# Gated cross-attention and a mixture of experts on one core: attention's batches without a loop, another order of first loads and steps, other barriers

## The chip, the core and the metric

The kernel runs on one core of a Trainium2 chip. A core has five engines with programs of their own: TensorE (PE in the profile, its weight loads PEld), VectorE (DVE), ScalarE (ACT), GpSimd (POOL) and SyncE (SP), which issues most of the DMA transfers. They wait for each other through semaphores. The metric is the device time of one execution in microseconds, lower is better. All times below are microseconds from the start of the profiled span, unless said otherwise.

## What is computed

```python
def xattn(q_in, kv_in, mask, Wq, Wk, Wv, Wo):     # 16 batches of 512 tokens, width 512
    q = einsum('bsi,ihd->bshd', q_in, Wq)          # 16 query heads of 32
    k = einsum('bsi,ihd->bshd', kv_in, Wk)         # 4 key heads
    v = einsum('bsi,ihd->bshd', kv_in, Wv)
    q_g = q.reshape(b, s, KVH, G, HD).sum(axis=3)  # the 4 query heads of a group are added
    ...
    attn = softmax(where(mask, scores, -inf) / HD ** 0.5)
    out = einsum('bhsa,bhad->bhsd', attn, v)
    return out.reshape(b, s, KVH * HD) @ Wo

def moe(x, gate_w, gate_b, w1, b1, w2, b2):       # 8192 tokens, 8 experts, top 2, 1280 places each
    ...                                            # ranks by cumsum, x gathered by expert
    h = relu(einsum('ecd,edh->ech', xin, w1) + b1)
    out = einsum('ech,ehd->ecd', h, w2) + b2
    ...                                            # weighed, scattered and added by token

x = x + tanh(g_xattn[0]) * xattn(layernorm(x), ctx_1024, mask, Wq, Wk, Wv, Wo)
x = x + tanh(g_ffn[0]) * moe(layernorm(x), gate_w, gate_b, w1, b1, w2, b2)
```

## The kernel before, in words

There are two phases, each a block of the language in which every engine has its own program. At a block's end stands a barrier of all engines; before it each engine has a DRAIN instruction.

**The attention phase** (lines 72 to 910) goes through the 16 batches, 512 tokens each. A batch is cut into 16 units (four blocks of 128 query rows by four heads), and every engine's program is written by its `emit(b, ...)` over 16 slots, one for each unit, with steps of four batches in flight: the loads and projections of batch b + 1 (`nxt`), the softmax of batch b (`main`), and the output, the second layer norm and the routing of batches b - 1 and b - 2. Tables of slots (`A_AT`, `A_OUT`, `T_...`) say in which slot a step stands. `bodies` (line 306) calls `emit` for b = -1 (nothing but the first projections), 0 and 1, then a loop of five rounds with two batches each (2 to 11), then batches 12 to 15 and two more that finish. In the loop counts are registers, and `since` adds a semaphore step behind a wait.

A block of query rows goes: scores on PE (line 829, s_ps), mask added and row extreme on DVE (line 650, the first instruction of a batch by which the stretches below are cut), exponential on ACT (575), turned by PE (767), moved out by ACT and DVE (583, 679). Projections go through the two banks of a_ps; `ring_free` orders their users.

What stands ahead of batch 0: SP loads context, wk, x, wq (into the buffer of mask_bias), wv, and, when GpSimd's constants are set, mask_u8, wo, gate_w, gate_b and the two gates g_raw (`rest_in`). x of batch 1 is loaded into x_sb once batch 0's x is normalised (383), batch 2's once batch 1's is (384). PE turns xn (four chunks), then the context with q's products between, then k and v. DVE takes x's statistics (629), adds up wq by groups (613), takes the statistics of batch 1's x, scales wo by the gate's tanh (621) and turns the mask into a bias (622). ACT's tanh (548) waits for all of `rest_in` and stands ahead of the move of kT. GpSimd computes constants, writes the initial slot table (446, 10,240 entries of 8 bytes) and normalises x (448 to 466). In batch 0 SP also issues 20 transfers of zeros (379, 380).

**The expert phase** (lines 913 to 1270) has a loop over experts; each weight tile is loaded into `staged`, split into a high part by ACT (1125) and a low part by DVE (1171), and every product is three matmuls (67 to 69). Gathered rows are turned by PE (1222), copied by ACT (1119) and DVE (1165). Before the first product: GpSimd writes an identity (1065), SP loads the slots (`take`), the first weight tiles and the bias rows b1; GpSimd gathers four row tiles (1079); PE turns the bias first (1212), ACT moves it (1114), and only then come the rows.

## Time and profile before

| | us |
|---|---|
| median of 3 runs (lowest to highest) | 2572.46 (2569.65 to 2573.05) |
| the profiled execution | 2574.93 |
| its span, first to last instruction | 2573.0 |
| busy in it: PE | 2450.8 (95%) |
| ACT | 1042.6 (41%) |
| DVE | 939.9 (37%) |
| POOL | 569.2 (22%) |

Busy shares are means over phases with different limits: attention and the seam are the first 750 us or so, the experts the rest. A stretch of the profile is read by what its engines wait for. In a row of the timeline the bracket at the end is the time that the engine stood idle before the instruction, and what ended it; "issue" there is time in which the engine waited for nothing that the profile shows. The granted clock (PEclk) is a share of TensorE's full clock of 2.4 GHz.

### The profile page before, as it was taken

The page shows a single profiled execution, that of the slowest core. Times are in us where ns is not written, and L with a number is a line of the kernel's source. Part 1 is how long each engine was busy: PE and PEld are TensorE (multiplying, and loading weights), DVE is VectorE, ACT ScalarE, POOL GpSimd, SP SyncE. Part 2 cuts the span into 40 slices and gives each one's busy share as a digit, 9 for nine tenths or more (in the row PEclk, how much of TensorE's full clock was granted, in tenths as well). Part 3 has the DMA queues.
Part 4 walks back from the last instruction along what each step waited for, and adds up shares of the span by engine and source line. Part 5 has one row for each costly group of instructions (what it writes and reads, how often), then busy time and mean ns, then how long its engine had stood idle before and what let it go on. Part 6 is the DMA issues. An engine that isn't in the chain of part 4 may idle for free.

```text
span 2573.0 us, 39808 instructions
## 1 busy us (share of the span) xinstructions
PE 2450.8 (95%) x13377; PEld 2002.5 (78%) x13377; DVE 939.9 (37%) x2102; ACT 1042.6 (41%) x2019; POOL 569.2 (22%) x872
## 2 busy tenths in 40 slices
PE   4999989999749999999999999999999999999998
PEld 3666556666438998898889889888988988898897
DVE  3676657666523132124123312411331241133111
ACT  2666556566424343234234323423432352243222
POOL 2354545464530111110011111001111101110000
PEclk8999989999869999999999999999999999999999
DMA  8444434343233133114113311421331142132101
GB/s 182 164 129 127 135 103 144 115 143 103 88 97 106 32 100 83 25 40 118 41 29 102 84 25 32 122 45 29 94 92 25 24 129 46 29 94 71 17 10 15
DMA packets 181057, 205.13 MB, mean 80 GB/s; under 512 B 36593, under 2 KB 103953, under 8 KB 180881
## 3 DMA queue, kind: packets, MB, share of 16 engines
q1 hardware_dynamic: 158688, 160.72, 20.9%
q0 software_dynamic: 22192, 42.15, 9.2%
q8 instruction: 100, 1.64, 0.3%
q14 instruction: 77, 0.62, 0.1%
HBM read 142.86 MB, written 59.98 MB: 79 GB/s over the span
## 4 chain that ended last, share of the span: by engine, by line
PE 70%; DMA 0%; issue 0%; DVE 0%; ACT 0%; POOL 0%; SPq 0%; POOLq 0%; DVEq 0%; ACTq 0%
PE h_ps L67 12%; PE h_ps L69 12%; PE h_ps L68 11%; PE y_ps L69 11%; PE y_ps L68 11%; PE y_ps L67 11%; PE t_ps L1222 1%; DMA b_rows<-in_b 0%; POOL out_rows L1104 0%; POOLq L914 0%; ACT y_sb L1132 0%; DVE xT_lo L1165 0%; DVE w_lo L1171 0%; SPq L1034 0%; SPq L1036 0%
## 5 line engine op out<-in xcount | busy, mean ns | idle before, releaser
L1148 ACT ACTIVATE h<-h_ps,b1T 128x384 f32<-128x384 f32 (+1 forms) x384 | 236.9, 617 | 1169.1 <-PE h_ps L69 1169.1
L1196 DVE TENSOR_TENSOR h_lo<-h,h_hi 128x384 fp32r<-128x384 f32 (+1 forms) x384 | 232.1, 604 | 1283.2 <-ACT h_hi L1149 1283.2
L67 PE MATMUL h_ps<-xT_hi,w_lo 128*128 128x384 f32 (+1 forms) x1536 | 546.1, 356 | 3.6 <-issue 2.1
L69 PE MATMUL h_ps<-xT_hi,w_hi 128*128 128x384 f32 (+1 forms) x1536 | 546.1, 356 | 0.0
L68 PE MATMUL h_ps<-xT_lo,w_hi 128*128 128x384 f32 (+1 forms) x1536 | 544.4, 354 | 0.0
L67 PE MATMUL y_ps<-w_hi,h_lo 128*128 128x512 f32 x1280 | 505.4, 395 | 0.0
L69 PE MATMUL y_ps<-w_hi,h_hi 128*128 128x512 f32 x1280 | 503.5, 393 | 0.0
L68 PE MATMUL y_ps<-w_lo,h_hi 128*128 128x512 f32 x1280 | 502.4, 393 | 0.0
L1104 POOL DMA_INDIRECT out_rows<-y_sb,give x80 | 131.6, 1645 | 883.0 <-ACT y_sb L1132 865.9
L67 PEld LDWEIGHTS h_ps<-xT_hi,w_lo 128*128 128x128 f32 x1536 | 289.4, 188 | 37.0 <-issue 6.1
L68 PEld LDWEIGHTS h_ps<-xT_lo,w_hi 128*128 128x128 f32 x1536 | 289.1, 188 | 30.7
L69 PEld LDWEIGHTS h_ps<-xT_hi,w_hi 128*128 128x128 f32 x1536 | 288.9, 188 | 20.2
L69 PEld LDWEIGHTS y_ps<-w_hi,h_hi 128*128 128x128 f32 x1280 | 240.3, 188 | 51.4
L68 PEld LDWEIGHTS y_ps<-w_lo,h_hi 128*128 128x128 f32 x1280 | 240.7, 188 | 42.9
L67 PEld LDWEIGHTS y_ps<-w_hi,h_lo 128*128 128x128 f32 x1280 | 240.8, 188 | 42.4
L1073 POOL DMA_INDIRECT x_rows<-xn_table,take x76 | 76.0, 1001 | 730.4 <-PE t_ps L1222 699.0
L1149 ACT ACTIVATE h_hi<-h_ps,b1T 128x384 fp32r<-128x384 f32 (+1 forms) x384 | 234.0, 609 | 0.0
L575 ACT ACTIVATE probs<-probs,row_min 128x512 f32<-128x512 f32 x256 | 181.7, 711 | 102.6 <-DVE row_min L650 102.6
L650 DVE CUSTOM_DVE_ANT_0 probs<-s_ps,mask_bias 128x512 f32<-128x512 f32 x256 | 161.5, 687 | 122.2 <-PE s_ps L829 95.4
L1171 DVE TENSOR_TENSOR w_lo<-staged,w_hi 128x1024 fp32r<-128x1024 f32 x128 | 156.8, 1226 | 70.9 <-ACT w_hi L1125 70.0
L767 PE MATMUL s_ps<-ident,probs 128*128 128x128 f32 x1024 | 139.1, 280 | 8.9 <-ACT probs L575 8.7
L767 PEld LDWEIGHTS s_ps<-ident,probs 128*128 128x128 f32 x1024 | 121.4, 147 | 29.9 <-ACT probs L575 19.5
(120 smaller groups left out, 2320.9 us busy)
## 6 DMA issues: line engine op xcount, KB each, us to landing
staged<-in_w SPq DMA_DIRECT2D x256, 256.0 KB, 2.9
ctx_sb<-in_ctx SPq DMA_DIRECT2D x16, 1024.0 KB, 5.5
x_sb<-in_x SPq DMA_DIRECT2D x16, 1024.0 KB
x_again<-in_x SPq DMA_DIRECT2D x64, 256.0 KB
out_rows<-x SPq DMA_DIRECT2D x64, 256.0 KB
xn_table<-xn SPq DMA_DIRECT2D x64, 256.0 KB, 2.3
out_rows<-zeros SPq DMA_DIRECT2D x10, 256.0 KB, 6.2
xn_table<-zeros SPq DMA_DIRECT2D x10, 256.0 KB, 6.2
```

The costliest lines, as they stand in the source:

```text
L67: nc.tensor.matmul(out, w_lo, x_hi, start=start, stop=False)
L68: nc.tensor.matmul(out, w_hi, x_lo, start=False, stop=False)
L69: return nc.tensor.matmul(out, w_hi, x_hi, start=False, stop=stop)
L575: nc.scalar.activation(probs[:, h], probs[:, h], ACT.Exp, bias=row_min[:, h], scale=-1.0, accum_out=row_sum[:, u:u + 1]).then_inc(exped, 1)
L650: nc.vector.tensor_tensor_reduce(probs[:, h], s_ps[:, h], mask_bias[:, q], -SCALE, 1e30, ALU.add, ALU.min, row_min[:, h]).then_inc(masked, 1)
L767: return nc.tensor.transpose(to, of, ident[:])
L1073: nc.gpsimd.indirect_dma_start(out=x_rows[:, t % 2], out_offset=None, in_=a["xn2_table"], in_offset=bass.IndirectOffsetOnAxis(ap=take[:, t ...
L1104: nc.gpsimd.indirect_dma_start(out=a["out"], out_offset=bass.IndirectOffsetOnAxis(ap=give[:, t0 + i, 0:1], axis=0), in_=y_sb[:, i], in_off ...
L1148: nc.scalar.activation(h[:, g % 2, 0:n], h_ps[:, g % 2, 0:n], ACT.Relu, bias=bias)
L1149: nc.scalar.activation(h_hi[:, g % 2, 0:n], h_ps[:, g % 2, 0:n], ACT.Relu, bias=bias)\
L1171: nc.vector.tensor_tensor(w_lo[:, f], staged[:, f % 2], w_hi[:, f].bitcast(F32), ALU.subtract)\
L1196: nc.vector.tensor_tensor(h_lo[:, g % 2, 0:n], h[:, g % 2, 0:n], h_hi[:, g % 2, 0:n].bitcast(F32), ALU.subtract).then_inc(h_lo_set, 1)
```

## The change

`bodies` writes batches 2 to 14 one after the other; no loop is left in the attention phase, and all counts are constants.

The first steps have an order of their own (`FIRST_STEPS`): context, k, x, q, v, all in slot 0 of the round b = -1. `count_at` gives the counts by it. ACT issues wk and mask_u8 itself, ahead of its work. SP loads context, x, wq, batch 1's x (into xn2, which is idle then; `x_of`), wv; batch 2's x and the five small loads follow when batch 0's x is normalised. The mask's conversion follows the sum of wq on DVE; tanh and wo move into batch 0 (slots 3 and 6), and PE waits for wo before the first output product.

Both blocks are opened with `no_gpsimd_drain=True`: GpSimd's DRAIN before the barrier is gone. In the expert phase the bias rows are turned behind the four row tiles and into a bank of h_ps, and the second weight tile is split ahead of the rows.

```diff
@@ bodies
-            with eng.Fori(0, 5) as i:
-                emit(i * 2 + 2, 0, True, True, True, True)
-                emit(i * 2 + 3, 1, True, True, True, True)
-            emit(BATCHES - 4, 0, True, True, True, True)
-            emit(BATCHES - 3, 1, True, True, True, True)
-            emit(BATCHES - 2, 0, True, True, True, True)
+            for b in range(2, BATCHES - 1):
+                emit(b, b % 2, True, True, True, True)
@@ the first steps
+        FIRST_STEPS = [("c", 0), ("c", 1), ("c", 2), ("c", 3), ("k", 0),
+                       ("x", 0), ("x", 1), ("x", 2), ("x", 3), ("q", 0), ("v", 0)]
+        def count_at(n, what, k):
+            return n * NA + (A_STEPS if n else FIRST_STEPS).index((what, k)) + 1
-        LOADS = 6
+        LOADS = 5
-        PREPARE_AT = {2: "q", 14: "rest"}
+        PREPARE_AT = {(-1, 2): "q", (-1, 3): "mask", (0, 6): "wo"}
+        def x_of(r):
+            return xn2 if r == 1 else x_sb
@@ the blocks (both)
-        block = ctx.enter_context(nc.Block())
+        block = ctx.enter_context(nc.Block(no_gpsimd_drain=True))
@@ sync
             sp.dma_start(ctx_sb[:], c_v[0]).then_inc(ctx_in, 16)
-            sp.dma_start(wk_raw[:], a["wk"].rearrange("(c p) h e -> p c (h e)", p=P)).then_inc(wk_in, 16)
             sp.dma_start(x_sb[:], x_v[0]).then_inc(x_in, 16)
...
+            sp.dma_start(xn2[:], x_v[1]).then_inc(x_early_in, 16)
...
-            for to, of in loads:
-                sp.dma_start(to, of).then_inc(rest_in, 16)
...
                         sp.wait_ge(xn_set, NT)
-                        sp.dma_start(x_sb[:], x_v[1]).then_inc(x_in, 16)
...
+                        sp.dma_start(x_sb[:], x_v[2]).then_inc(x_in, 16)
+                        for to, of in loads:
+                            sp.dma_start(to, of).then_inc(rest_in, 16)
@@ scalar
+            act.dma_start(wk_raw[:], a["wk"].rearrange("(c p) h e -> p c (h e)", p=P)).then_inc(wk_in, 16)
+            act.dma_start(mask_u8[:], a["mask"].rearrange("(t p) k -> p t k", p=P)).then_inc(mask_in, 16)
...
-                    if isinstance(b, int) and b < 0 and s == 13:
+                    if isinstance(b, int) and b == 0 and s == 3:
                         act.wait_ge(rest_in, 16 * LOADS)
                         nc.scalar.activation(g_tanh[:], g_raw[:], ACT.Tanh).then_inc(tanh_set, 1)
@@ tensor
+                    if b < 0 and s == 0:
+                        for what, k in FIRST_STEPS:
+                            if what in "kqv":
+                                pe.wait_ge(*{"k": (wk_in, 16), "q": (prepared, 1), "v": (wv_in, 16)}[what])
+                            for part in range(2 if what in "kq" else 1):
+                                prepare(n, what, k, part)
...
+                    if isinstance(b, int) and b == 0 and s == T_Y[0]:
+                        pe.wait_ge(gate_step, GD)
@@ expert phase: scalar (vector the same with w_low, x_low)
-            act.wait_ge(b1_turned, 1)
-            nc.scalar.activation(b1T[:], t_ps[:, 1, 0:P], ACT.Copy).then_inc(b1_set, 1)
...
             w_high(0, 0)
+            w_high(0, 1)
             for t in range(EARLY):
                 x_high(0, t)
-            for f in range(1, AHEAD):
+            act.wait_ge(b1_turned, 1)
+            nc.scalar.activation(b1T[:], h_ps[:, 1, 0:P], ACT.Copy).then_inc(b1_set, 1)
+            for f in range(2, AHEAD):
                 w_high(0, f)
@@ expert phase: tensor
-            pe.wait_ge(b1_in, 16)
-            nc.tensor.transpose(t_ps[:, 1, 0:P], b1_rows[:], ident[:]).then_inc(b1_turned, 1)
-            pe.wait_ge(b1_set, 1)
...
             for t in range(EARLY):
                 turn(0, t, early=True)
+            pe.wait_ge(b1_in, 16)
+            nc.tensor.transpose(h_ps[:, 1, 0:P], b1_rows[:], ident[:]).then_inc(b1_turned, 1)
+            pe.wait_ge(b1_set, 1)
```

PE's program from its beginning to the first scores (s_ps<-kT,qT), before; `ident` rows are turns, `xn` the normalised x, `ctx_sb` the context, wq_sum gives q, wk_raw k, wv_raw v:

```order
L767 MATMUL a_ps<-ident,xn 128x128 x16
L767 MATMUL a_ps<-ident,ctx_sb 128x128 x8
L796 MATMUL a_ps<-xT,wq_sum 128x512 x2
L767 MATMUL a_ps<-ident,ctx_sb 128x128 x4
L796 MATMUL a_ps<-xT,wq_sum 128x512 x2
L767 MATMUL a_ps<-ident,ctx_sb 128x128 x4
L796 MATMUL a_ps<-cT,wk_raw 128x512 x4
L773 MATMUL a_ps<-wv_raw,cT 128x128 x8
L829 MATMUL s_ps<-kT,qT 128x512 x4
```

and after:

```order
L782 MATMUL a_ps<-ident,ctx_sb 128x128 x16
L812 MATMUL a_ps<-cT,wk_raw 128x512 x4
L782 MATMUL a_ps<-ident,xn 128x128 x16
L812 MATMUL a_ps<-xT,wq_sum 128x512 x4
L788 MATMUL a_ps<-wv_raw,cT 128x128 x8
L847 MATMUL s_ps<-kT,qT 128x512 x4
```

The context's turns and k stand ahead of x's, and q and v between x and the first scores.

DVE's program ahead of the first mask add (the row with ISA), before; BN_STATS and BN_AGGR are the statistics of x, of batch 1 in these rows:

```order
L629 BN_STATS stats<-x_sb 128x6
L634 BN_AGGR mean_var<-stats 128x2
L621 TENSOR_SCALAR wo<-wo_raw,g_tanh 128x512
L622 TENSOR_SCALAR mask_bias<-mask_u 128x2048
L629 BN_STATS stats<-x_sb 128x6
L634 BN_AGGR mean_var<-stats 128x2
L650 ISA probs,row_min<-s_ps,mask_bias 128x512
```

and after, from the beginning (`xn` in the fifth row is the buffer xn2, whose number is left out):

```order
L644 BN_STATS stats<-x_sb 128x6 x4
L649 BN_AGGR mean_var<-stats 128x2 x4
L623 TENSOR_REDUCE wq_sum<-mask_bias 128x128 x4
L630 TENSOR_SCALAR mask_bias<-mask_u 128x2048
L644 BN_STATS stats<-xn 128x6
L649 BN_AGGR mean_var<-stats 128x2
```

The mask's conversion has moved ahead of the statistics of batch 1's x, and the scaling of wo has left this stretch.

SP's transfers up to the first zeros, before:

```order
L357 DMA ctx_sb<-in_ctx 128x4x512
L358 DMA wk_raw<-in_wk 128x4x128
L359 DMA x_sb<-in_x 128x4x512
L361 DMA mask_bias<-in_wq 128x4x512
L362 DMA wv_raw<-in_wv 128x4x128
L372 DMA mask_u<-in_mask 128x4x512
...
L372 DMA g_raw<-in_g_ffn 128x1
L383 DMA x_sb<-in_x 128x4x512
L390 DMA ctx_sb<-in_ctx 128x4x512
L387 DMA x_sb<-in_x 128x4x512
```

and after:

```order
L373 DMA ctx_sb<-in_ctx 128x4x512
L374 DMA x_sb<-in_x 128x4x512
L375 DMA mask_bias<-in_wq 128x4x512
L376 DMA xn<-in_x 128x4x512
L377 DMA wv_raw<-in_wv 128x4x128
L395 DMA x_sb<-in_x 128x4x512
L397 DMA g_raw<-in_g_xattn 128x1
...
L397 DMA gate_w<-in_gate_w 128x4x8
L403 DMA ctx_sb<-in_ctx 128x4x512
```

Batch 1's x is the fourth transfer, batch 2's the sixth, and the small loads follow it.

## Rows read from the trace of the kernel before

**Rows 1.** The page's chain of work that ended last, by line.

```profile
PE h_ps L67 12%; PE h_ps L69 12%; PE h_ps L68 11%; PE y_ps L69 11%; PE y_ps L68 11%; PE y_ps L67 11%; PE t_ps L1222 1%; DMA b_rows<-in_b 0%; POOL out_rows L1104 0%; POOLq L914 0%; ACT y_sb L1132 0%; DVE xT_lo L1165 0%; DVE w_lo L1171 0%; SPq L1034 0%; SPq L1036 0%
```

**Rows 2.** Stretches: length, busy PE, PEld, DVE, ACT, POOL, clock, DMA share, GB/s.

```profile
44.56:84.91 40.35, 33.88 (x215) 23.32 (x216) 21.60 (x58) 21.84 (x53) 9.89 (x19) 0.88 0.70 247
84.91:122.91 38.00, 37.25 (x286) 24.04 (x289) 24.38 (x65) 24.62 (x59) 13.33 (x26) 1.00 0.42 141
122.91:537.05 414.14, 390.48 (x2879) 258.42 (x2872) 281.62 (x890) 248.50 (x600) 216.72 (x426) 0.97 0.42 128
537.05:653.55 116.50, 114.23 (x865) 75.37 (x866) 80.75 (x259) 74.67 (x180) 61.59 (x123) 1.00 0.36 110
```

**Rows 3.** Waits (total, times, longest), the loop's branch on DVE, two of DVE's timeline.

```profile
DVE probs L650 <- issue: 26.8, 4, 7.6
...
L311 DVEq COMPARE_BRANCH x5: 55/63/63, 197.1 to 533.6; - x5
...
204.27 0.69 DVE L650 CUSTOM_DVE_ANT_0 probs<-s_ps,mask_bias 128x512 f32<-128x512 f32 x1 [6.72 <-issue]
...
575.89 0.69 DVE L650 CUSTOM_DVE_ANT_0 probs<-s_ps,mask_bias 128x512 f32<-128x512 f32 x1 [3.02 <-PE s_ps L829]
```

**Rows 4.** Timeline of the first 60 us: start, duration, engine, line, operation.

```profile
10.02 2.47 DVE L629 BATCH_NORM_STATS2 stats<-x_sb 128x6 f32<-128x512 f32 x4 [10.02 <-DMA x_sb<-in_x]
...
14.06 3.86 DVE L613 TENSOR_REDUCE wq_sum<-mask_bias 128x128 f32<-128x512 f32 x4 [1.28 <-DMA mask_bias<-in_wq]
...
18.12 3.74 PE L767 MATMUL a_ps<-ident,xn 128*128 128x128 f32 x16 [18.12 <-POOL xn L465]
...
28.86 3.67 PE L796 MATMUL a_ps<-cT,wk_raw 128*128 128x512 f32 x8 [0.79 <-issue]
...
35.38 0.20 ACT L548 ACTIVATE g_tanh<-g_raw 128x2 f32<-128x2 f32 x1 [6.62 <-DMA g_raw<-in_g_ffn]
...
36.22 2.94 PE L773 MATMUL a_ps<-wv_raw,cT 128*128 128x128 f32 x16 [3.69 <-ACT kT L566]
...
38.23 0.69 DVE L629 BATCH_NORM_STATS2 stats<-x_sb 128x6 f32<-128x512 f32 x1 [20.30 <-DMA x_sb<-in_x]
...
41.13 1.22 DVE L622 TENSOR_SCALAR mask_bias<-mask_u 128x2048 f32<-128x2048 uint8 x1
...
56.85 1.40 PE L829 MATMUL s_ps<-kT,qT 32*128 32x512 f32 x8 [4.38 <-DVE pT_sb L679]
```

**Rows 5.** DMA issues (KB, us to landing), and two stretches as in rows 2.

```profile
wv_raw<-in_wv SPq DMA_DIRECT2D x1, 256.0 KB, 20.5
...
8.00:10.00 2.00, 0.00 (x0) 0.00 (x0) 0.00 (x0) 0.00 (x0) 0.14 (x1) 1.00 1.05 390
14.00:16.00 2.00, 0.00 (x0) 0.00 (x0) 1.94 (x3) 0.00 (x0) 1.81 (x4) 1.00 1.27 13
```

**Rows 6.** The barrier between phases: GpSimd's DRAIN (ns, start), its next instruction.

```profile
L73 POOLq DRAIN x1: 7096/7096/7096, 731.1 to 731.1; - x1
...
738.45 0.20 POOL L1065 MEMSET ident<- 128x128 f32 x1 [8.65 <-POOLq L73]
```

**Rows 7.** The expert phase's first steps: timeline, and the gathers' landing (page).

```profile
y_sb<-xn_table,take POOLq DMA_INDIRECT x4, 3.9
...
745.22 0.94 POOL L1079 DMA_INDIRECT y_sb<-xn_table,take  x1 [0.30 <-issue]
...
749.18 1.94 PE L1222 MATMUL t_ps<-ident,y_sb 128*128 128x128 f32 x8 [0.93 <-DVE xT_lo L1165]
...
751.79 0.69 DVE L1165 TENSOR_TENSOR xT_lo<-t_ps,xT_hi 128x512 fp32r<-128x512 f32 x1 [0.16 <-ACT xT_hi L1119]
...
752.63 0.76 PE L67 MATMUL h_ps<-xT_hi,w_lo 128*128 128x512 f32 x1 [1.50 <-DVE xT_lo L1165]
```

**Rows 8.** The last barrier: DRAINs of GpSimd and SP, ns and start.

```profile
L914 POOLq DRAIN x1: 10152/10152/10152, 2562.6 to 2562.6; - x1
...
L914 SPq DRAIN x1: 7/7/7, 2571.1 to 2571.1; - x1
```

More of the change, by code:

```diff
@@ L281, in ring_free @@
             bank = RING[r][2]
+            if b < 0:
+                before = [step for step in FIRST_STEPS[:FIRST_STEPS.index((what, k))] if RING[ring_at(*step)][2] == bank]
+                if before:
+                    since(eng, a_hi, count_at(0, *before[-1]))
+                return
             while True:
@@ L297, in ring_free @@
             else:
[L298 removed]
+                since(eng, a_hi, count_at(seq, what, k))
         x_v = a["x"].rearrange("b (t p) d -> b p t d", p=P)
@@ L328, in leaves @@
         def leaves(slot, b, par, main, nxt):
+            if b < 0:
+                return [(A_STEPS.index(step), 0, 0) for step in FIRST_STEPS] if slot == 0 else []
+            if b == 0:
+                main = False
             return [(j, b + 1 - at // UNITS, par if at // UNITS else 1 - par) for j, at in enumerate(A_OUT)
@@ L845, in emit @@
                         v_tiles(ring_bank("late", 0), NT // 2).then_inc(late_made, 1)
-                    for what, k, part in A_AT.get(s, []) if nxt else []:
+                    for what, k, part in A_AT.get(s, []) if nxt and b >= 0 else []:
                         prepare(n, what, k, part)
```

73 lines of the change are left out of this document (33 added, 40 removed).

## Prediction

> **What bounds the kernel now.** I read the views from the outside in. First the chain of work that ended last, by line [rows 1]: some 68% of the span is the expert phase's products (the helper's lines 67 to 69, into h_ps and y_ps). From the first of them at 752.63 us [rows 7] to the end PE has no hole worth naming, and the diff leaves that loop as it is. So only what lies before 752.63 us and the last few microseconds behind the products can move.
>
> Then the table of busy time by stretch, cut where a batch of attention does its first mask add (L650 on DVE) [rows 2]. Batch 0 takes 40.35 us, batch 1 38.00, the ten batches of the loop (2 to 11) 414.14, and the three straight ones behind it (12 to 14) 116.50, which is 38.83 each. No engine is full in a batch; what is late in a straight one is the scores that DVE waits for, 3.02 us at 575.89 [rows 3]. At four of the loop's five ends it is something else: DVE stands before its first add for nothing that the profile shows ("issue"), 26.8 us in four times, 6.72 us at 204.27, just behind the loop's branch at 197.1 [rows 3].
>
> Third the start [rows 4, 5]: x lands at 10.02 and PE begins at 18.12, but the first mask add comes only at 44.56. Two waits do that. ACT stands 6.62 us for the last of the small loads (35.38) before it may move kT out, and DVE stands 20.30 us for batch 1's x (38.23) with the mask's conversion (41.13) queued behind it. Last the seam between the phases and the end: GpSimd's drain [rows 6, 8].
>
> **The change part by part.** The loop written out. The ten batches took 414.14 us; at the straight batches' 38.83 they take 388.3: **-25.8 us**. Their instructions are the same, in the same order, so the straight rows are the nearest there are, and they already contain the next thing that is late, the 3.02 us for the scores. Bounds: batch 1, which does less, ran at 38.00 (-34.1); if only the named wait went, less the 3.02 that takes its place, it is 26.8 - 4 x 3.02 = 14.7 (-14.7). I take the rows of whole batches, since a stall on DVE also holds ACT and PE, and the granted clock of the loop's stretch is 0.97 against 1.00 behind it [rows 2].
>
> Here a rule speaks against the gain. The row: a branch on DVE lasts 55 to 63 ns, and at 197.1 one is followed by an add at 204.27 that waited 6.72 us for no one [rows 3]. The Trainium skill (Advanced Engine Details and Errata, Control Flow Timing) gives a compare-and-branch some 108 ns; by that alone five loop ends cost half a microsecond, and the sum would be 25.3 us smaller. The trace agrees for the instruction and not for what follows it.
>
> The start. Of x, turned and multiplied: mask_u (256 KB) is now loaded ahead of or beside x, which at the 390 GB/s of the stretch from 8 to 10 us [rows 5] is 0.67 us. So x lands at 10.7, and the same steps (statistics, GpSimd's normalising) bring x's turns on PE to 18.79; they last 3.74, to 22.5. The context's turns and k now stand ahead of them on PE, between the context's landing and 18 us, when PE did nothing: free. Then q, priced as k (eight records, 3.67): 26.2; then v, 2.94: 29.1; then the scores and the first add, which followed the mask's end (42.35) by 2.2: **31.3, -13.3 us**. What must be there by then: the mask (wq at 14.06 + 0.67, its reduction 3.86, the conversion 1.22: 19.8, hidden by 9 us); wv before v, at 26.2; and x of batch 1, whose four statistics (some 3.2 us) stand ahead of the first add on DVE, by 28. These two are the open ones. wv landed 20.5 us after its issue, since from 12 us on the DMA engines were taken up and moved 13 GB/s [rows 5] (the slot table's 10,240 entries of 8 bytes, with wv and the mask beside them); now batch 1's x, 1 MB, comes through that stretch ahead of wv. The trace has no large load there. At the full rate 1 MB is 2.7 us, so wv at 24.1 + 2.7 = 26.8, within a microsecond of when v wants it, and x a little earlier; at worst both land when the last small load did, at 35.4, and the first add is at 38.6 (-6). If x came at 10.02 it is -14. I take the middle one, as the 1 MB loads of the first 12 us did run at that rate.
>
> Batch 0. PE stood 4.38 us at 56.85 for DVE's copies [rows 4], which in DVE's program stand behind the statistics of batch 2's x, and that x could be loaded only when batch 1's had been normalised in the same buffer. It is now issued some 19 us in, right after batch 0's normalising, as x_sb is free then (batch 1's x lies in xn2). So 40.35 - 4.4 = 36.0, and a little for the clock, 0.88 against 1.00 in batch 1 [rows 2]: 35.5, **-4.8 us**. New is ACT's wait for the five small loads, now in batch 0's slot 3, some 7 us behind the first add, at 38; behind it are queued two xT moves and the next four exponentials, for which PE and DVE wait. The loads were done by 35.4; now they follow a 1 MB load: some 38. PE's wait for wo at slot 11 is far behind that. Context 1 comes behind them, before it is wanted at slot 6. Bounds 0 to -6.
>
> The seam. GpSimd's DRAIN begins at 731.1, when the wait for its last scatter is over, and lasts 7.10 us; its next instruction starts at 738.45, and so do the other engines, which have nothing left to do by then [rows 6]. Without it the barrier's own steps, some 0.2 us, are left: **-7.1 us** (bound 0, if what the drain waits for holds GpSimd's next instructions as well).
>
> The expert phase's start. What gates is the fourth gather: issued at 745.22, landing 3.9 later (749.1), then its turn (half of 1.94), ACT's copy (0.6), DVE's subtraction (0.69) and some 0.2 between them: 751.6 against 752.63, **-1.0 us**. The stall that goes is that of the bias's load, which held the first turn; the bias is now turned behind the four rows, during the last ACT and DVE steps (0.45 on PE, 0.3 on ACT), and so hidden. The second weight tile is split before the rows on ACT and DVE, which stand idle then. Bounds 0 to -1.3.
>
> The end. GpSimd's drain ends at 2572.8, SP's wait for the scatters at 2571.1 [rows 8]: **-1.7 us**. Where the drain's work is done anyway behind the span it could cost up to 7.1 - 1.7 = 5.4. The Trainium skill (Runtime: NRT & Kernel Launch, The ~15µs preamble/postamble breakdown) has a barrier of all engines behind every kernel; by that the 1.7 us may be kept from the measured time, and the sum be that much smaller. No row here shows it.
>
> Sum: 25.8 + 13.3 + 4.8 + 7.1 + 1.0 + 1.7 = 53.7. The profiled execution took 2574.93 us, 2573.0 of it span; that leaves 2521.2. It lay 2.5 above the median of the runs shown (2572.46), so the median to expect is **2518.8, say 2519 us**.
>
> **The rivals.** A, the loads come late. Batch 1's x or wv is caught in the slow stretch, or the small loads hold ACT in batch 0: the start and batch 0 then give 8 instead of 18.1: 2529 us. For it: the 20.5 us of wv; against: x, on which the chain to q hangs, passes before that stretch, and what comes behind it has some 14 us.
>
> B, the drain's time comes back. GpSimd's next instruction (the identity of the expert phase) waits as long as the drain did: 7.1 and 1.7 stay, 2527.5 us. For it: the scatters had all landed before the drain began, so the rows don't show what it waits for. Against: nothing of the kernel's own is under way then either, so the 7.10 us look like the instruction's own.
>
> C, the loop's excess is not the branch's. By the rule named above, the straight batches would keep some 2.5 us each: 2544 us. Against: the batches behind the loop are built by the same code and don't have it.
>
> D, slower. Code that isn't looped must be brought in too. If DVE met the same hole (6.72, less the 3.02 that it waits anyway: 3.7 us) on straight code as well, the 53.7 us are eaten from 15 holes on; two in each of the ten batches are 74 us, and the time is some 2592. Against: batches 12 to 14 are straight already, at 38.83 three times over, without one such wait.
>
> **How the numbers follow.** The forecast as worked out has 0.73, A 0.13, B 0.08, C 0.04, D 0.02. The forecast's own spread (start -6 to -14, batch 0, the loop between -25 and -34) is some 2510 to 2526. The range reaches on to A and B, 2529 and 2527.5, with a little for the median's own scatter (2569.65 to 2573.05): 2510 to 2531; C, D and the ends of A are left out. A measurement of this kernel can tell some 0.2% from no change, 5 us. All cases but D are faster by more: faster 0.97, same 0.01, slower 0.02.
>
> **What would show it.** In the profile after: DVE's "issue" wait before L650's successor gone, and ten batches at 38.8 each; the first mask add near 31, batch 0 near 35.5 and no DVE wait for x in it; GpSimd's first instruction of the expert phase less than 1 us behind the landing of the last scatter; the first product some 13.5 us behind that (21.7 before). It is wrong if ACT or DVE wait for a DMA between 25 and 45 us, if a straight batch takes over 40 us, or if GpSimd's memset behind the seam starts late.

## The result and the profile after

The changed kernel takes 2542.22 us (median of 4 runs, 2540.41 to 2545.34) against 2572.76 for the kernel before, measured beside it: a ratio of 0.988, 95% interval 0.9867 to 0.9892. It is faster by 30.5 us, not by 53.7; the predicted 2519, and its range to 2531, are missed. The profiled execution took 2545.34 us, 2543.6 of it span, 29.4 less than the span before.

The view of stretches of the changed kernel, cut at the first mask add (now L665) of batches 0, 1, 2, 12 and 15, answers [rows 2] (columns as there):

```profile
43.56:80.00 36.44, 33.36 (x215) 22.53 (x216) 21.80 (x58) 22.01 (x54) 10.42 (x19) 0.91 0.72 258
80.00:117.50 37.50, 36.75 (x277) 23.78 (x278) 24.39 (x64) 24.63 (x59) 12.83 (x25) 1.00 0.42 141
117.50:513.58 396.08, 382.70 (x2881) 251.58 (x2882) 279.62 (x891) 248.57 (x600) 217.30 (x427) 0.99 0.43 134
513.58:630.08 116.50, 114.23 (x865) 75.32 (x865) 80.78 (x260) 74.66 (x180) 61.58 (x123) 1.00 0.35 110
```

Each stretch set against the prediction's terms:

| | predicted us | first profile us |
|---|---|---|
| start to the first mask add (44.56 before, 43.56 now) | -13.3 | -1.0 |
| batch 0 | -4.8 | -3.9 |
| batch 1 | 0 | -0.5 |
| ten batches, loop written out | -25.8 | -18.1 |
| batches 12 to 14 | 0 | 0 |
| batch 15's first mask add to the first expert product (99.08, now 92.61) | -8.1 | -6.5 |
| from there to the end | -1.7 | +0.5 |
| sum | -53.7 | -29.5 |

Two rows carry the miss. The first is the start; the timeline of the changed kernel there, to be read against [rows 4]:

```profile
27.93 3.79 DVE L623 TENSOR_REDUCE wq_sum<-mask_bias 128x128 f32<-128x512 f32 x4 [14.36 <-DMA mask_bias<-in_wq]
...
31.78 5.73 PE L812 MATMUL a_ps<-xT,wq_sum 128*128 128x512 f32 x8 [9.24 <-DVE wq_sum L623]
...
39.59 0.69 DVE L644 BATCH_NORM_STATS2 stats<-xn 128x6 f32<-128x512 f32 x1 [6.51 <-DMA xn<-in_x]
...
40.37 2.05 PE L788 MATMUL a_ps<-wv_raw,cT 128*128 128x128 f32 x16 [2.86 <-DMA wv_raw<-in_wv]
...
43.56 0.69 DVE L665 CUSTOM_DVE_ANT_0 probs<-s_ps,mask_bias 128x512 f32<-128x512 f32 x1 [0.68 <-PE s_ps L847]
...
19.27 12.40 SPq L397 DMA_DIRECT2D g_raw<-in_g_xattn  x1
```

wq's reduction, which began at 14.06 before, now waits for wq's load until 27.93; q waits for it 9.24 us on PE, and behind it batch 1's x and wv come one after the other, at 39.59 and 40.37. It is these two that set the first add: q's products were done at 37.51, and PE then stood another 2.86 us for wv. SP itself stands 12.40 us in one small load's issue. The steps on PE and DVE did change places as planned; the data came late.

The second is the ten batches. Nine of them take 38.83 us each, batch 8 takes 46.58. GpSimd's and PE's timelines there:

```profile
341.07 0.98 POOL L546 DMA_INDIRECT slot_table<-info,slot_i  x1 [0.30 <-issue]
348.44 0.99 POOL L546 DMA_INDIRECT slot_table<-info,slot_i  x1 [6.39 <-issue]
...
356.27 0.69 PE L782 MATMUL y_ps<-ident,inv_wide 128*128 128x128 f32 x2 [5.84 <-POOL inv_wide L492]
```

Between the 42nd and the 43rd of the 128 scatters into the slot table GpSimd stands 6.39 us for nothing named; its next copy (inv_wide) comes late, and PE waits for that. The kernel before has the same stall at the same scatter. The row was in its trace, and the prediction hadn't read it:

```profile
364.57 0.99 POOL L532 DMA_INDIRECT slot_table<-info,slot_i  x1 [7.60 <-issue]
```

### The profile page after: what moved, and what is told of

The parts are those of the page before. It is cut to its first block, busy times and chain, and to the rows that moved or that the text cites. A ratio compares the mean times of both kernels' runs of the same rounds, so it can differ in the third digit from the quotient of the medians.

```text
span 2543.6 us, 37668 instructions
## 1 busy us (share of the span) xinstructions
PE 2444.5 (96%) x13377; PEld 1993.8 (78%) x13377; DVE 937.9 (37%) x2102; ACT 1043.0 (41%) x2019; POOL 570.3 (22%) x872
## 4 chain that ended last, share of the span: by engine, by line
PE 71%; DMA 0%; POOL 0%; issue 0%; ACT 0%; DVE 0%; DVEq 0%; ACTq 0%
PE h_ps L67 12%; PE h_ps L69 12%; PE h_ps L68 12%; PE y_ps L69 12%; PE y_ps L68 12%; PE y_ps L67 11%; PE t_ps L1237 1%; DMA y_sb<-xn_table,take 0%; POOL out_rows L1122 0%; POOL y_sb L1097 0%; DMA take<-slot_table 0%; ACT y_sb L1147 0%; DVE y_sb L1201 0%; DVE xT_lo L1183 0%; ACT xT_hi L1134 0%
## 5 line engine op out<-in xcount | busy, mean ns | idle before, releaser
L665 DVE CUSTOM_DVE_ANT_0 probs<-s_ps,mask_bias 128x512 f32<-128x512 f32 x256 | 161.5, 687 | 111.1 <-PE s_ps L847 111.1
L1140 ACT ACTIVATE w_hi<-staged 128x1024 fp32r<-128x1024 f32 x128 | 135.8, 1061 | 22.6 <-DMA staged<-in_w 22.4
L546 POOL DMA_INDIRECT slot_table<-info,slot_i x128 | 126.6, 989 | 66.2 <-issue 40.4
```

What stands on the lines that cost most here:

```text
L546: nc.gpsimd.indirect_dma_start(out=a["slot_table"], out_offset=bass.IndirectOffsetOnAxis(ap=slot_i[:, k, t:t + 1], axis=0), in_=info[:, k, ...
L665: nc.vector.tensor_tensor_reduce(probs[:, h], s_ps[:, h], mask_bias[:, q], -SCALE, 1e30, ALU.add, ALU.min, row_min[:, h]).then_inc(masked, 1)
L1140: nc.scalar.activation(w_hi[:, f], staged[:, f % 2], ACT.Copy).then_inc(w_hi_set, 1)
```

## The experiments

Every time below stands beside the kernel before on the same chip; from chip to chip that one took 2573.5 to 2578.2 us. Batches, first adds and products are read from each run's timeline.

### The loop written out, and nothing else

```diff
 (before)
-            with eng.Fori(0, 5) as i:
-                emit(i * 2 + 2, 0, True, True, True, True)
...
+            for b in range(2, BATCHES - 1):
+                emit(b, b % 2, True, True, True, True)
```

> The kernel before, with attention's batches written out and nothing else changed. In the kernel before, one of the ten loop batches (the ninth, 48.07 us) held a GpSimd stall of 7.60 us at the 43rd of the 128 indirect scatters into the slot table, and the changed kernel, without a loop, has a stall of 6.39 us at the same 43rd scatter. Theory 1 (this stall is not the loop's, it counts descriptors): the stall stays at the 43rd scatter, nine of the ten batches take 38.8 us, the one with the stall 46 to 48, and the gain is 25.8 - 8 = 17.8 us, some 2554.7 us. Theory 2 (the prediction's: all of the excess is the loop's): ten batches at 38.8, gain 25.8, some 2546.7 us. Theory 3 (straight code has holes of its own, from being brought in): stalls on PE, ACT or DVE at other places than the 43rd scatter, gain under 15 us, over 2557 us.

Measured: 2583.15 us against 2578.22, ratio 1.0023 (1.0011 to 1.0035). No gain at all. Yet the ten batches did what theory 1 says: 396.42 us, nine at 38.83, and GpSimd's stall of 7.20 us again at the 43rd scatter. Batch 15's first add came 19.9 us earlier than before. All of it was lost again in the expert phase, from the first product to the last 1834.4 us instead of 1807.9. Its loop's end on PE in this run:

```profile
1183.11 0.49 PE L67 MATMUL h_ps<-xT_hi,w_lo 128*128 128x512 f32 x1
1186.33 0.79 PE L68 MATMUL h_ps<-xT_lo,w_hi 128*128 128x512 f32 x1 [2.72 <-issue]
1186.92 0.63 PE L69 MATMUL h_ps<-xT_hi,w_hi 128*128 128x512 f32 x1
...
1186.00:1190.00 4.00, 3.67 (x10) 2.97 (x11) 0.00 (x0) 0.00 (x0) 0.00 (x0) 0.59 0.41 129
```

One product behind the loop's branch PE stands 2.72 us for nothing named, and the products after it take 0.63 us instead of 0.39: the granted clock of the next 4 us is 0.59 (the last row), mostly the lower of its two levels, 1.2 GHz, after PE had stood still. The view of waits of the expert phase has this in one line, here for before_straight:

```profile
PE h_ps L68 <- issue: 13.8, 5, 3.0
```

The diff doesn't touch that loop. What it moved is the loop's address: PE's program ahead of it became longer. PE's code comes in pieces of 16,384 bytes, on the page of before_straight this queue (packets, MB, share of 16 engines):

```profile
q8 instruction: 119, 1.95, 0.3%
```

By the trace's records of single transfers one piece came at 1180.38, just behind the branch, and the next only at 1184.10. (In the next run, straight_shift, where PE doesn't stand still there, the same two come at 1181.47 and 1182.50.)

### The experts' loop moved by 17 instructions, and moved back

```diff
 (before_straight: 17 instructions; the changed kernel the same with range(476): 239)
             bodies(emit, pe)
+            for _ in range(32):
+                pe.wait_ge(prepared, 2)
```

> The kernel before with attention's batches written out (as in the run before_straight), and 17 further instructions on PE between attention and the experts (waits that are long met), so that the experts' loop begins 17 instructions of 64 bytes further on, in the same place as in the changed kernel. In before_straight PE stood 2.72 us for nothing named ("issue") one product behind each of the six loop ends of the expert phase, then ran at half clock for some 2.7 us; its code came in pieces of 16,384 bytes, one fetched at 1180.38 and the next only at 1184.10 us. Theory 1 (the loop's target lies a few instructions ahead of the end of such a piece, so PE runs dry until the next one has come): with the target 17 further on, behind that end, the six stalls go, the expert phase takes 1808 us again instead of 1834, and the time is some 25 us under before_straight's, 18 to 20 under the kernel before. Rival (the stalls come from what else runs at the loop's end, its loads and GpSimd, or from the straight code ahead being longer): the stalls stay, no more than 3 us under before_straight.

Measured: 2556.69 us against 2573.5, ratio 0.9937 (0.9924 to 0.995): 16.8 us faster than before, where without the 17 waits it was 4.9 slower. The expert phase takes 1809.9 us. The waits of its loop, as in the line above:

```profile
PE h_ps L67 <- issue: 3.5, 5, 0.9
```

> The changed kernel with 239 further instructions on PE (waits that are long met) at the end of attention, where PE stands idle for some 20 us. The experts' loop then begins where it did in before_straight but for one instruction, counted in pieces of 16,384 bytes (256 instructions). Theory 1: six stalls of 2.5 to 3 us on PE behind the loop's ends with half clock after each, some 4 us apiece, 24 to 26 us in all: 2566 to 2570 us, nearly all of the change's gain lost without an operation of the work being moved. Rival: no such stalls, the time as the changed kernel's 2542 or up to 8 above, if the added waits don't fit into PE's idle time.

Measured: 2574.08 us against 2573.5, ratio 0.9997 (0.9986 to 1.0008): the changed kernel's whole gain is gone, with not one operation of the work moved. Its waits:

```profile
PE h_ps L68 <- issue: 12.3, 5, 2.6
```

The stalls are back, at the same product. They explain half: the expert phase took 1824.9 us, 15 more than in the changed kernel, since the granted clock fell behind two of the five only (products of 0.39 us behind the other three). Behind the first stall, of 2.57 us, and the fourth, of 2.58, the stretches were (columns as in [rows 2]):

```profile
1192.30:1196.30 4.00, 4.00 (x10) 3.13 (x10) 0.00 (x0) 0.00 (x0) 0.00 (x0) 0.50 0.29 95
1882.20:1886.20 4.00, 3.99 (x18) 3.29 (x18) 0.00 (x0) 0.94 (x2) 0.00 (x0) 1.00 0.36 118
```

So the stall's length alone doesn't say whether the clock falls; what does wasn't found. The other 14 are the 239 waits themselves, which didn't fit into PE's idle time: the seam took 106.9 us instead of 92.6. My 24 to 26 for the stalls was too much, and 8 for the waits too little.

Both runs speak for theory 1. By the instructions in the traces PE's program ahead of the loop is 16 instructions longer in the changed kernel than in before_straight, 17 longer in straight_shift and 255 longer in after_shift. That the stall is gone at 16 and 17 and back at 255 fits a piece of 256 instructions. Where in the piece the target lies is inferred: with the end of a piece put three instructions behind before_straight's target (where PE ran dry), it stands 3 ahead of an end in before_straight and 4 in after_shift, but 13 or 14 behind one in the changed kernel and in straight_shift, and over 150 ahead of the next in the kernel before. The Trainium skill (Runtime: NRT & Kernel Launch, Instruction fetch mechanics) says that code is fetched in sequence in blocks of 16 KiB and that a taken branch out of the window waits for a fetch; the runs agree, and add that the place of the target in its block decides the price.

### The slot table's filling later

```diff
 (after)
-            nc.gpsimd.dma_start(a["slot_table"].rearrange("(n p) c -> p n c", p=P), unused[:]).then_inc(routed, 16)
...
+                    if b == 0 and s == 12:
+                        nc.gpsimd.dma_start(a["slot_table"].rearrange("(n p) c -> p n c", p=P), unused[:])...
```

> The changed kernel, with the first filling of the slot table (10,240 entries of 8 bytes, GpSimd's queue) issued in batch 0's slot 12 instead of at 4.6 us. Theory 1 (these entries are what held wq, batch 1's x and wv back): wq lands at 14 to 15 us instead of 27.9, wv by 24 to 27 instead of 40.3, the first mask add comes at 31 to 33 instead of 43.56, and the time is 10 to 12 us lower, some 2531 us. Rival (the new order of the large loads is what costs, one more megabyte and the mask ahead): wq or wv still after 25 us, first mask add after 39, 2538 to 2542 us. The GpSimd stall at the 43rd scatter stays by every theory, since as many descriptors stand ahead of it.

Measured: 2530.3 us against 2578.22, ratio 0.9818 (0.9801 to 0.9834). Its start:

```profile
13.53 3.85 DVE L624 TENSOR_REDUCE wq_sum<-mask_bias 128x128 f32<-128x512 f32 x4
...
19.03 0.69 DVE L645 BATCH_NORM_STATS2 stats<-xn 128x6 f32<-128x512 f32 x1
...
25.99 1.95 PE L789 MATMUL a_ps<-wv_raw,cT 128*128 128x128 f32 x16
...
29.08 0.69 DVE L666 CUSTOM_DVE_ANT_0 probs<-s_ps,mask_bias 128x512 f32<-128x512 f32 x1 [6.75 <-PE s_ps L848]
```

Behind x no load is waited for any more, and the first add comes at 29.08, 14.5 us earlier than in the changed kernel and 2.2 earlier than predicted. The view of DMA gives the rate in 40 slices from 8 to 48 us, 1 us each; first the changed kernel, then this one:

```profile
GB/s 366 364 363 386 155 19 30 7 14 26 29 86 58 54 89 79 124 60 43 58 65 147 270 237 196 139 99 87 100 175 159 282 157 207 295 280 373 381 406 406
```

```profile
GB/s 359 362 370 389 381 389 383 353 91 0 0 0 25 154 389 393 89 1 241 359 393 387 404 406 406 404 406 404 416 383 397 399 408 397 404 381 115 25 0 59
```

The entries of 8 bytes are in the engines from 12 us on: from 13 us on the rate is 7 to 30 GB/s for 6 us and under 130 for ten more, where the same loads without them run on at over 350. Theory 1 holds; the stall at the 43rd scatter stayed (6.63 us).

### The filling in few pieces: whole, half, and in the kernel before

```diff
 (after_table_rows, before_table_rows)
-            ...dma_start(a["slot_table"].rearrange("(n p) c -> p n c", p=P), unused[:])...
+            ...dma_start(a["slot_table"].rearrange("(e p n) c -> p e (n c)", e=E, p=16),
+                         unused[0:16]...to_broadcast([16, E, CAP // 16 * 2]))...
```

> The changed kernel, with the slot table filled at the same place with the same numbers, but in 128 rows of 640 bytes instead of 10,240 entries of 8. Theory 1 for the start: the first mask add at 31 to 33 us as with the late filling, 10 to 12 us gained. For GpSimd's stall at the 43rd scatter: theory A (a ring of descriptors runs full; the filling takes 640 entries on each of 16 DMA engines, a scatter 8 or 9) says that it moves some 70 scatters back, to about the 113th, in the fifteenth batch (batch 14), still some 7 us: 2531 us in all. Theory B (the stall belongs to the place in the program or to the time since the start) says that it stays at the 43rd. Theory C (it is the filling's own doing, for instance work on it that is put off) says that it is gone: some 2523 us.

Measured: 2521.4 us against 2578.22, ratio 0.9782 (0.9769 to 0.9796). First add at 29.51, ten batches 388.4, no stall at the 43rd scatter, nor within any batch's eight. The 113th is the first of its batch; its row here, and in after_table_late for comparison:

```profile
657.31 1.11 POOL L548 DMA_INDIRECT slot_table<-info,slot_i  x1 [1.94 <-issue]
```

```profile
660.66 1.10 POOL L547 DMA_INDIRECT slot_table<-info,slot_i  x1 [0.17 <-issue]
```

It waits 1.94 us for nothing named where 0.17 is usual: theory A as to the place. Its price of some 7 us was wrong here.

> The changed kernel with the slot table filled half in 5,120 entries of 8 bytes (experts 0 to 3) and half in 64 rows of 640 bytes (experts 4 to 7). Theory A (a ring of descriptors for each DMA engine runs full: 640 entries and 42 scatters of 9, some 1,020, in the kernel before and after; 8 entries and 112 scatters of 9 with rows alone, where the 113th scatter waited 1.94 us against 0.17): 320 + 4 entries leave room for some 77 scatters, so the stall is at the 77th to 79th, in the tenth batch's scatters, with 5 to 8 us. With 8 for a scatter it would be the 82nd. Theory B (it belongs to the place or to the time since the start): the 43rd. Theory C (the filling's size only decides whether there is one): none, or at the 43rd. The start: the slow stretch is half as long, so wq lands between 15 and 24 us and the first mask add comes at 30 to 38; the time is between 2525 and 2540 us.

Measured: 2536.14 us against 2573.5, ratio 0.9854 (0.984 to 0.9868); the first add at 36.43, and the stall here:

```profile
490.65 0.97 POOL L556 DMA_INDIRECT slot_table<-info,slot_i  x1 [0.30 <-issue]
496.72 0.98 POOL L556 DMA_INDIRECT slot_table<-info,slot_i  x1 [5.10 <-issue]
```

That is the 78th scatter, the only long gap within a batch. With 8 entries and one for the semaphore on each engine for a scatter of 128 rows, the sums at the stall are 641 + 43 x 9 = 1,028, 326 + 78 x 9 = 1,028 and 9 + 113 x 9 = 1,026, and one scatter earlier 1,019, 1,019 and 1,017: one size of ring, between 1,019 and 1,025 entries, fits all three (worked out from these places, not read anywhere).

> The kernel before, loop and all, with the slot table filled in 128 rows of 640 bytes. Of the 25.8 us by which the loop's ten batches exceed straight ones, the share of GpSimd's stall at the 43rd scatter goes (48.07 us for that batch; the same stall cost 7.75 to 8.1 us in straight code), and in the start the small loads, batch 1's x and wv no longer come through the slow stretch. By theory: the ten batches 404 to 408 us instead of 414, the first mask add at 34 to 40 instead of 44.56, some 11 to 18 us gained. Rival (the stall in the loop's batch stood beside other waits and cost nothing of its own; the start is bound by batch 1's x, which is loaded only after normalising): ten batches still 412 or more, and under 5 us gained.

Measured: 2551.4 us against 2573.5, ratio 0.9913 (0.99 to 0.9926), 22.1 us, more than expected. The first add comes at 36.46, batch 0 takes 35.59, and the ten batches:

```profile
110.06:518.87 408.81, 389.48 (x2879) 258.85 (x2872) 281.75 (x891) 248.80 (x600) 216.79 (x426) 0.98 0.42 129
```

Of the 25.8 us of excess over straight batches, 5.3 were the stall's; 20.5 stay with the loop. The start gave 8.1 and batch 0 4.8. What no theory had is at the seam. GpSimd's drain, which this kernel still has, and the first instruction behind it:

```profile
L73 POOLq DRAIN  x1: 1379/1379/1379, 714.7 to 714.7; - x1
...
716.37 0.20 POOL L1067 MEMSET ident<- 128x128 f32 x1 [2.94 <-POOLq L73]
```

The drain takes 1.38 us instead of 7.10 [rows 6], with the same 128 scatters ahead of it. So its 7.1 us hang on the 10,240 entries of 8 bytes as well, and aren't the instruction's own.

### What put wq into the slow stretch

```diff
 (after)
-            act.dma_start(mask_u8[:], a["mask"].rearrange("(t p) k -> p t k", p=P)).then_inc(mask_in, 16)
...
             sp.dma_start(wv_raw[:], ...).then_inc(wv_in, 16)
+            sp.dma_start(mask_u8[:], a["mask"].rearrange("(t p) k -> p t k", p=P)).then_inc(mask_in, 16)
```

> The changed kernel with the mask's load (256 KB) moved from ACT's queue, where it goes out ahead of or beside x, to the end of SP's first loads, behind wv. The slow stretch from 12 to 13 us on is shown to be the slot table's entries; open is what put wq into it, which before had landed by 14.06 us and now by 24 to 28. Theory 1 (the mask's 256 KB ahead of it): wq's reduction starts at 14 to 17 us again and q's products follow x's turns by 23; batch 1's x and wv stay in the slow stretch, so the first mask add is still at 38 to 44 and the time within 4 us of the changed kernel's 2542. Rival (the megabyte of batch 1's x right behind it, or another order on the queues): wq still after 22 us.

Measured: 2543.92 us against 2578.15, ratio 0.9875 (0.9859 to 0.989).

```profile
16.34 3.94 DVE L623 TENSOR_REDUCE wq_sum<-mask_bias 128x128 f32<-128x512 f32 x4 [3.80 <-DMA mask_bias<-in_wq]
...
35.20 3.78 PE L788 MATMUL a_ps<-wv_raw,cT 128*128 128x128 f32 x16 [10.18 <-DMA wv_raw<-in_wv]
...
35.94 1.23 DVE L630 TENSOR_SCALAR mask_bias<-mask_u 128x2048 f32<-128x2048 uint8 x1 [15.67 <-DMA mask_u<-in_mask]
```

wq is in time again, so it was the mask's 256 KB ahead that put it into the slow stretch (theory 1). It gains nothing: wv and the mask are caught instead, and the first add is at 41.07. So wq's lateness wasn't what set the first add.

### The seam taken apart

```diff
 (after_bias_first: the changed kernel with the old start of the expert phase)
@@ ACT (DVE with w_low and x_low likewise)
+            act.wait_ge(b1_turned, 1)
+            nc.scalar.activation(b1T[:], t_ps[:, 1, 0:P], ACT.Copy).then_inc(b1_set, 1)
             w_high(0, 0)
-            w_high(0, 1)
             for t in range(EARLY):
                 x_high(0, t)
-            act.wait_ge(b1_turned, 1)
-            nc.scalar.activation(b1T[:], h_ps[:, 1, 0:P], ACT.Copy).then_inc(b1_set, 1)
-            for f in range(2, AHEAD):
+            for f in range(1, AHEAD):
@@ PE: b1_rows turned ahead of the rows, into t_ps
...
 (after_seam_undone: the same, and in both blocks)
-        block = ctx.enter_context(nc.Block(no_gpsimd_drain=True))
+        block = ctx.enter_context(nc.Block())
```

> The changed kernel itself, on the chip of the next three runs, so that they can be set against it: 0.988 of the kernel before, the first mask add at 40 to 45 us (43.56 in its first profile; 44.57 and 44.11 in two profiles of kernels with the same start), GpSimd's stall of 6 to 7 us at the 43rd scatter, batch 0 between 32.4 and 36.5 us.

Measured: 2542.56 us against 2574.88, ratio 0.9881 (0.9865 to 0.9896); first add at 42.45, stall of 6.85 us at the 43rd scatter.

> The changed kernel with the start of the expert phase as it was: the bias turned ahead of the rows, the second weight tile split behind them. The prediction's theory: the turn of the rows waits for the bias's load again, the first product comes 1.0 us later (0 to 1.3), 1 us in all, which is within what the runs scatter, so that the seam in the profile decides. Rival: nothing, since the gathers' landing gates either way (in the changed kernel the first product comes 8.26 us behind the fourth gather's issue, 7.41 before).

Measured: 2540.3 us, ratio 0.9865 (0.985 to 0.988): by the times no difference that can be told. By the profile the old start is the better one. The changed kernel's first profile:

```profile
712.08 1.23 DVE L1189 TENSOR_TENSOR w_lo<-staged,w_hi 128x1024 fp32r<-128x1024 f32 x1 [18.17 <-ACT w_hi L1140]
...
712.41 1.72 POOL L1097 DMA_INDIRECT y_sb<-xn_table,take  x1 [0.30 <-issue]
...
714.43 1.21 POOL L1097 DMA_INDIRECT y_sb<-xn_table,take  x1 [0.30 <-issue]
...
722.69 0.76 PE L67 MATMUL h_ps<-xT_hi,w_lo 128*128 128x512 f32 x1 [1.29 <-DVE xT_lo L1183]
```

and after_bias_first:

```profile
709.06 0.95 POOL L1097 DMA_INDIRECT y_sb<-xn_table,take  x1 [0.30 <-issue]
...
710.32 0.95 POOL L1097 DMA_INDIRECT y_sb<-xn_table,take  x1 [0.30 <-issue]
...
716.75 0.76 PE L67 MATMUL h_ps<-xT_hi,w_lo 128*128 128x512 f32 x1 [1.50 <-DVE xT_lo L1182]
```

With the change DVE's subtractions of the first two weight tiles run beside the third and fourth gather, and these take 1.72 and 1.21 us on GpSimd instead of 0.95 each; the first product comes 12.87 us behind the first gather's issue (709.82) instead of 10.28 (706.47). All nine profiles with the changed start have it (12.4 to 12.9), neither of the two here with the old one (10.3). In each of them a gather that begins inside such a subtraction ends 0.81 to 0.83 us behind the subtraction's end, as if it had waited for it. The Trainium skill (SBUF — State Buffer, SBUF: two separate sides) says that a DVE operation with two inputs in SBUF shares a pair of ports with a GpSimd operation that reads SBUF, and that whichever comes second waits. The rows agree with that (the subtraction reads `staged` and w_hi, the gather `take`); the timing is shown here, not the port.

That is only a part of the 2.6 us. The fourth gather lands 10.21 us behind the first one's issue instead of 7.35, 2.9 later: 1.0 of it is there by the end of its issue, and the other 1.8 arise between that and its landing, for which PE waits in the changed kernel:

```profile
714.85 0.38 SPq L1052 DMA_DIRECT2D staged<-in_w  x1
...
715.27 0.51 SPq L1054 DMA_DIRECT2D staged<-in_w  x1
...
717.86 1.11 PE L1237 MATMUL t_ps<-ident,y_sb 128*128 128x128 f32 x4 [1.73 <-DMA y_sb<-xn_table,take]
...
720.07 1.12 PE L1237 MATMUL t_ps<-ident,y_sb 128*128 128x128 f32 x4 [1.10 <-DMA y_sb<-xn_table,take]
```

With the first two tiles split early `staged` is free early, and SP loads 1 MB of further weights (four transfers, 713.33 to 715.27) beside the gathers; in after_bias_first the first of these loads comes only 2.12 us behind the fourth gather's issue. That these loads hold the gathers back is likely and not shown: no run moves them alone, and the bias's turn and the second tile were put back together.

> The changed kernel with the whole seam as it was: bias ahead of the rows, and GpSimd's drain back in both barriers. The prediction's sum for these: 7.1 + 1.0 at the seam and 1.7 at the end, 9.8 us above the changed kernel. By the profiles so far the drain alone gave 5.8 at the seam (98.37 against 92.58 from the last batch's first mask add to the first product) and 2.1 at the end, so 8 to 9. Rival (the drain is paid in part by what comes behind it, as the first gather, issued 3.56 us behind the first instruction instead of 2.93): no more than 6.

Measured: 2550.26 us, ratio 0.9909 (0.9896 to 0.9923), 10.0 above after_bias_first, from which it differs by the drains alone. GpSimd's first instruction of the expert phase:

```profile
709.77 0.20 POOL L1083 MEMSET ident<- 128x128 f32 x1 [8.67 <-POOLq L73]
```

8.67 us against 1.55 in after_bias_first, so 7.1 at the seam, and from the last product to the end 12.80 against 11.05, 1.75. An earlier run with the drains back and the new start kept:

> The changed kernel with GpSimd's drain put back into both barriers. The prediction's theory: the drain's 7.1 us at the seam and 1.7 at the end come back, +8.8, some 2551 us. Rival (the drain waits for work that GpSimd's next instructions would wait for too): no more than 2 us, 2542 to 2544. By the trace of the changed kernel the seam, from batch 15's first mask add to the first product, is 6.5 us shorter and the end 1.6, bias and second weight tile included: if these two gave nothing, +8.1, some 2550.

Measured: 2550.05 us against 2578.22, ratio 0.9895 (0.9879 to 0.991); first instruction 8.67 behind as well. By the ratios this run would put the drains at some 4 us (0.9895 against 0.988 and 0.9881), not 8.8; but the changed kernel wasn't measured on that chip. Its seam is 98.4 us against 92.6 and 91.1 in two profiles of the changed kernel. What the drains cost rests on their rows and on the pair of runs on one chip, after_bias_first and after_seam_undone.

### Versions that beat both

> The changed kernel with the slot table filled in rows and the experts' loop written out too. In the kernels whose loop begins in a good place PE still stands some 0.4 to 0.9 us for nothing named behind each of the loop's ends (2.1 to 3.5 us in five). Theory: these go and nothing comes for them, 2 to 5 us under the 2521.4 measured for the filling in rows (on a chip where the kernel before took 2578.2), a ratio of some 0.977 to 0.976. Rival (straight code must be fetched as well; with all of the experts written out some 27,500 instructions on PE, stalls of their own): as slow or slower, and PE waits for nothing named in straight code.

Measured: 2518.42 us against 2574.88, ratio 0.9782 (0.9769 to 0.9795). The waits for nothing named behind PE's loop ends are gone and the expert phase takes 1804.8 us, 5.6 less than in after_table_rows; but the ratio is the same as that kernel's, on another chip, so the times don't show this gain.

> The changed kernel with the slot table filled in rows, the experts' loop written out, and the start of the expert phase as in the kernel before (bias ahead of the rows, second weight tile behind them). In seven profiles with the changed start the third gather took 1.72 to 1.92 us on GpSimd and the fourth 1.13 to 1.25, with DVE's subtraction of the weight tiles (1.23 us) beside each, and the first product came 12.5 to 12.8 us behind the first gather; in the two with the old start the gathers took 0.95 each, and the product came 10.3 behind. Theory: 2.2 us less than rows_unrolled (2518.4 where the kernel before took 2574.9), a ratio of 0.977, the first product 10.2 to 10.4 us behind the first gather. Rival: the gathers slow down for another reason, product again 12.5 behind, no gain.

Measured: 2516.92 us against 2578.15, ratio 0.9763 (0.9749 to 0.9776), the lowest ratio of all: 61 us under the kernel before. Its interval overlaps that of rows_unrolled, so the times don't show the 2.2 us; the profile does: gathers of 0.95 us each, and the first product 10.26 behind the first of them.

## Why the prediction was wrong

**The start, 12.3 us short.** The step that failed is the price of batch 1's x and wv behind the slow stretch's beginning: "At the full rate 1 MB is 2.7 us, so wv at 24.1 + 2.7 = 26.8", taken "as the 1 MB loads of the first 12 us did run at that rate". They were waited for until 39.59 and 40.37. The 13 GB/s of [rows 5] were put down rightly to the slot table's entries, and then not applied to the megabyte that was sent into them. Even "at worst" (35.4) was too early; with wq in time wv came at 35.20 (after_mask_behind). For a second step failed as well: "wq at 14.06 + 0.67 [...] hidden by 9 us". wq's end stood at the edge of that stretch, 256 KB more ahead was enough (after_mask_behind), and it came at 27.93. A load caught there comes 13 to 14 us later than it was priced. But wq in time alone gives nothing (first add at 41.07). Rival A named the mechanism and the two loads, and left 8 us of 18.1 for start and batch 0; 4.9 were left. DVE's waits for DMA until 27.93 and 39.59 are the sign of being wrong that the prediction had set itself. The order of the steps was right: with the filling out of the way the first add is at 29.08, ahead of the 31.3 predicted.

**The loop, 7.7 us short.** The failed step is "the straight rows are the nearest there are", with the whole excess of 25.8 given to the loop. The sum of waits of DVE [rows 3] was read, not GpSimd's at the longest batch: the 43rd scatter's stall costs 7.75 us in straight code as well. Alone, the loop gave 17.7 (414.14 to 396.42 in before_straight) and with few entries 20.5 (408.81 to 388.3).

**The view that only what lies before 752.63 us can move.** It held, by chance. The expert loop's target slid in PE's code with everything ahead of it; 16 instructions fewer, and by before_straight's expert phase some 25 of the 30 us would have been lost (an estimate). Rival D had straight code stalling; it is the loop left behind it that does, at its branch, by its address. So the 108 ns of the rule weighed in the prediction (the branch's own rows have 55 to 63, about half) bound nothing here: behind the same branch PE stood 0.3 to 1.3 us, or 2.2 to 3.1 and often with a lower clock after it.

**The expert phase's start, wrong in sign.** "The second weight tile is split before the rows on ACT and DVE, which stand idle then" overlooked what runs beside it, the gathers' issue and SP's next weight loads: from GpSimd's first instruction to the first product it was 14.18 us before, 16.43 in the changed kernel and 13.87 in after_bias_first, so -1.0 became some +2.2.

**Right, in part by luck.** Both drains (7.1 and 1.75 measured, 7.1 and 1.7 predicted; rival B fell). But the reading that the 7.10 us are "the instruction's own" was wrong: with the table filled in rows the same drain took 1.38. Batch 0, -3.9 for -4.8, is near by luck: it took 32.4 to 36.8 us in the runs of this start, and with the loads in time 32.4 (after_table_late, after_table_rows), 8 less than before and beyond the bound of 6. Straight batches of 38.83. Rival C fell: no straight batch kept 2.5 us.

The table's 24.2 us are then 12.3 (start), 7.7 (loop), 0.9 (batch 0), 1.6 (seam: 3.2 lost at the experts' start, 1.6 given back by a shorter last batch) and 2.2 (behind it: the drain's 1.6 came, but the expert phase took 2.1 longer, 1810.1 us where profiles with a well-placed loop have 1807.0 to 1811.0), less 0.5 for batch 1.

**Open.** Whether it is code that comes late at the ends of attention's loop too, and on which engine (DVE was the one seen waiting), wasn't tried. Why the stall of a full ring lasts 5 to 7.6 us within a series of scatters and 1.9 ahead of one isn't settled, nor is why the drain is so much shorter with few entries.

## What to carry to other kernels

When a transfer of many small entries lies in the start, ask of every load what happens if it slips behind that edge, and count the entries: the same transfer filled a ring and stalled GpSimd 340 us later. The end of PE's loop was priced here by where its target lies in the code, so an edit ahead of a loop, on its engine, can cost or give back some 3 to 5 us for each pass; look for a wait for nothing named one instruction behind the branch. Before an engine "that stands idle" is given work, look at what GpSimd issues beside it and which loads its work sets free. And gains need not add up: with the filling in rows, leaving out the seam's drain is worth some 1.4 us (an estimate, from its row in before_table_rows) instead of 7.1.

## What the runs showed of the hardware that was not expected

- The place of a loop's target in PE's code: 2.2 to 3.05 us at each end with the target, by the count above, 3 or 4 instructions ahead of the end of a piece of 16,384 bytes, 0.4 to 1.3 with it 13 or 14 behind one; in before_straight against straight_shift 24.5 us of the expert phase in all.
- A transfer of 80 KB in 10,240 entries held other loads, which ran at 386 GB/s, to 7 to 30 for 6 us and under 130 for ten more; the same 80 KB in 128 entries cost nothing that shows.
- GpSimd's indirect DMAs stall once some 1,020 entries have gone to an engine's ring, wherever in the program that falls: the 43rd, the 78th or the 113th scatter.
- A gather's issue on GpSimd that begins inside a DVE subtraction of 1.23 us ends 0.82 us behind that subtraction, and takes up to 1.9 us instead of 0.95.
- GpSimd's DRAIN at the seam takes 7.1 us where the slot table was filled in 10,240 entries, 1.38 where it was filled in 128 rows.
